# Conditioned S5 block: the second norm's scale and shift behind the turn, b2 in the residual

### Which function is being tuned?

```python
# y: 128 batches x 32 steps x 128 features, in float32; t: the condition
mod = t @ Wm + bm
shift_a, scale_a, gate_a, shift_ff, scale_ff, gate_ff = split(mod, 6)
y_mod = ln(y) * (1 + scale_a) + shift_a
y = y + gate_a * s5(y_mod)            # a linear recurrence over the 32 steps, plus D * y_mod
scale_c, shift_c = split(t @ Wc + bc, 2)
y_norm = ln(y) * (1 + scale_c) + shift_c
y_mod = y_norm * (1 + scale_ff) + shift_ff
h = gelu(y_mod @ W1 + b1)             # 128 -> 512
return y + gate_ff * (h @ W2 + b2)    # 512 -> 128
```

### What was edited?

The second norm's scale and shift for chunks 2 to 6 are applied by VectorE behind the turn, to the turned bank, with turned tables scale2T and shift2T; GpSimd's shift is gone. b2 leaves the output bank: gate_ff times b2 (ff_shift) is added to the residual y1 by GpSimd. Chunk 0 uses the split float32r hidden layer. ScalarE rounds v between its third and fourth gelu, and VectorE takes the low part ahead of the second statistics. Loads and the order of work on the engines are changed with it.

```diff
# VectorE
-            def scale_w(c):
-                dve.tensor_tensor(steps(w_part[:, s, :]), steps(n2[:, s, :]), over_steps(scale2), ALU.mult)
+            def scale_v(c):
+                dve.wait_ge(w_in_psum, c + 1)
...
+                dve.tensor_tensor(steps(p_t2[:, :]), steps(p_t2[:, :]), over_steps(scale2T), ALU.mult)
+            def shift_v(c):
+                dve.tensor_tensor(steps(v[:, c % 2, :]), steps(p_t2[:, :]), over_steps(shift2T), ALU.add)
...
             for i in range(1, NC):
...
+                    raw1(i + 4)
+                    state(i + 2, 0)
+                gate_ff_output(i - 1)
+                    state(i + 2, 1)
+                add_residual(i - 1)
+                    mean1(i + 4)
...
+                    scale_v(i + 1)
+                    shift_v(i + 1)
+                    gate_state(i + 2)
                     add_state(i + 2)
+                    low_v(i + 1)
                     raw2(i + 2)
                     mean2(i + 2)
                     scale_input(i + 3)
# GpSimd
-            def shift_w(c):
-                pool.tensor_tensor(steps(w[:, c % RING, :]), steps(w_part[:, c % RING, :]), over_steps(shift2), ALU.add)
+            def residual_with_bias(c):
+                pool.tensor_tensor(steps(y1_ff[:, c, :]), steps(y1[:, c, :]), over_steps(ff_shift), ALU.add)
# ScalarE
             for i in range(1, NC):
                 gelu(0, i)
                 gelu(1, i)
...
                 gelu(2, i)
-                gelu(3, i)
                 if i + 1 < NC:
                     high_v(i + 1)
+                gelu(3, i)
# TensorE
             def hidden(f, c):
...
-                if c == 0:
-                    pe.matmul(p_h[f % 2][:, :], w1_sb[:, tile], v_first[:, :], start=True, stop=True)
-                    return
...
-            def ff_bias(c):
-                    pe.matmul(ff_bank[:, part.start * D:part.stop * D].rearrange("p (s d) -> p s d", d=D), ones_r[:, :],
-                              b2_split[:, :].unsqueeze(1).to_broadcast([128, width, D]), start=True, stop=False)
...
-            pe.matmul(p_h[1][:, 2 * D:3 * D], ones[:, :], rows[:, 8 * D:9 * D], start=True, stop=True)
+            turn(p_h[1][:, 2 * D:3 * D], scale2[:, :], NB)
+            turn(p_h[1][:, 3 * D:4 * D], shift2[:, :], NB).then_inc(ff_tablesT_in_psum, 1)
...
             for i in range(1, NC - 1):
                 hidden(0, i)
                 hidden(1, i)
-                ff_bias(i)
+                if i == NC - 2:
+                    feed_forward(3, i - 1)
                     state_inputs(i + 2)
+                ff_bank_free(i)
                 feed_forward(0, i)
                     state_carried(i + 2)
                 feed_forward(1, i)
+                if i not in (1, NC - 2):
+                    turn_w(i + 1)
                     state_outputs(i + 2)
                 hidden(2, i)
+                if i in (1, NC - 2):
+                    turn_w(i + 1)
                 hidden(3, i)
...
+                feed_forward(2, i)
+                    turn_n(i + 3)
+                if i < NC - 3:
+                    feed_forward(3, i)
```

More of the change, by code:

```diff
@@ L58, in conditioned_s5_block @@
         wmod = sb("wmod", [D, 8 * D])
-        rows = sb("rows", [128, 9 * D])
+        rows = sb("rows", [128, 8 * D])
         ones = sb("ones", [128, 128])
@@ L74, in conditioned_s5_block @@
         w2_sb = sb("w2_sb", [D, NF, D])
[L75 to L78, removed]
+        b2_rows = sb("b2_rows", [128, D])
         scale1T = sb("scale1T", [D, NB])
@@ L99, in conditioned_s5_block @@
         gate_ff = sb("gate_ff", [NB, D])
+        scale2T = sb("scale2T", [D, NB])
+        shift2T = sb("shift2T", [D, NB])
         log_step_row = sb("log_step_row", [1, 4, P])
@@ L137, in conditioned_s5_block @@
         n2 = sb("n2", [NB, RING, CW])
-        w_part = sb("w_part", [NB, RING, CW])
-        w = sb("w", [NB, RING, CW])
-        v_first = sb("v_first", [D, CW])
+        w_part = sb("w_part", [NB, 3, CW])
+        w = sb("w", [NB, 3, CW])
+        v = sb("v", [D, 2, CW])
         v_hi = sb("v_hi", [D, RING, CW], F32R)
@@ L143, in conditioned_s5_block @@
         h = sb("h", [D, 2, NF, CW])
+        ff_shift = sb("ff_shift", [NB, D])
+        y1_ff = sb("y1_ff", [NB, NC, CW])
         y2 = sb("y2", [NB, NC, CW])
@@ L171, in conditioned_s5_block @@
         const_chain, ident_ready = sem("const_chain"), sem("ident_ready")
-        ones_ready, ones_r_ready, signs_ready = sem("ones_ready"), sem("ones_r_ready"), sem("signs_ready")
+        ones_ready, signs_ready = sem("ones_ready"), sem("signs_ready")
         rows_zeroed = sem("rows_zeroed")
@@ L192, in conditioned_s5_block @@
         w1_hi_ready, w1_split = sem("w1_hi_ready"), sem("w1_split")
-        b2_hi_ready, b2_split_ready = sem("b2_hi_ready"), sem("b2_split_ready")
         raw_ready, stats_ready = [sem("raw1_ready"), sem("raw2_ready")], [sem("stats1_ready"), sem("stats2_ready")]
@@ L204, in conditioned_s5_block @@
         w_part_ready, w_ready, w_in_psum = sem("w_part_ready"), sem("w_ready"), sem("w_in_psum")
+        ff_tablesT_in_psum, ff_tablesT_ready = sem("ff_tablesT_in_psum"), sem("ff_tablesT_ready")
+        v_scaled, v_ready = sem("v_scaled"), sem("v_ready")
         v_hi_ready, v_lo_ready = sem("v_hi_ready"), sem("v_lo_ready")
         w1_done, h_ready, w2_done = sem("w1_done"), sem("h_ready"), sem("w2_done")
+        ff_shift_ready, residual_ready = sem("ff_shift_ready"), sem("residual_ready")
         gated_ff_ready, y2_ready, stored = sem("gated_ff_ready"), sem("y2_ready"), sem("stored")
@@ L244, in _ @@
             load_x(2)
+            sp.dma_start(d_rows[:, :], D_diag.rearrange("(o n) -> o n", o=1).broadcast_to([128, D])).then_inc(d_landed, 16)
             sp.dma_start(w1_sb[:, :], W1).then_inc(w1_landed, 16)
             sp.dma_start(w2_sb[:, :, :], W2.rearrange("(f k) d -> k f d", k=D)).then_inc(w2_landed, 16)
-            for row in (0, 32):
-                sp.dma_start(b2_rows[row:row + 1, :], b2.rearrange("(o n) -> o n", o=1)).then_inc(b2_landed, 16)
+            sp.dma_start(b2_rows[:, :], b2.rearrange("(o n) -> o n", o=1).broadcast_to([128, D])).then_inc(b2_landed, 16)
             for c in range(3, NC):
@@ L344, in second_scale @@
                 pool.tensor_tensor(scale2[:, :], scale_c[:, :], scale_ff[:, :], ALU.mult).then_inc(modulation2_ready, 1)
+            def residual_with_bias(c):
+                pool.wait_ge(ff_shift_ready, 1)
+                pool.wait_ge(y1_ready, c + 1)
+                pool.tensor_tensor(steps(y1_ff[:, c, :]), steps(y1[:, c, :]), over_steps(ff_shift), ALU.add) \
+                    .then_inc(residual_ready, 1)
             def second_shift():
@@ L364, in skip_tables @@
                 pool.wait_ge(skip_parts_ready, 1)
+                pool.wait_ge(d_landed, 16)
                 pool.tensor_tensor(gate_d[:, :], gate_a[:, :], d_rows[:, :], ALU.mult).then_inc(table_chain, 1)
@@ L372, in _ @@
             pool.wait_ge(rows_zeroed, 1)
-            pool.dma_start(rows[0:1, 8 * D:9 * D], D_diag.rearrange("(o n) -> o n", o=1)).then_inc(d_landed, 16)
             pool.dma_start(rows[0:1, 6 * D:8 * D], bc.rearrange("(o n) -> o n", o=1)).then_inc(bc_landed, 16)
@@ L391, in _ @@
             rstd_of(0, 0)
-            pool.memset(ones_r[:, :].bitcast(F32), 1.0)
-            pool.memset(b2_split[:, :].bitcast(F32), 0.0).then_inc(ones_r_ready, 1)
             carry_matrices()
@@ L400, in _ @@
             pool.wait_ge(w_ready, 1)
+            low_w1()
             skip_tables()
             shift_x(2)
-            low_w1()
             rstd_of(0, 3)
@@ L408, in _ @@
             add_skip(2)
-            rstd_of(0, 4)
             shift_x(3)
@@ L412, in _ @@
             rstd_of(1, 2)
+            rstd_of(0, 4)
             add_skip(3)
@@ L417, in _ @@
                     add_skip(i + 2)
-                if i + 1 < NC - 1:
-                    shift_w(i + 1)
                 if i + 3 < NC:
                     shift_x(i + 3)
+                if i + 4 < NC:
+                    rstd_of(0, i + 4)
                 if i + 2 < NC:
                     rstd_of(1, i + 2)
-                if i + 4 < NC:
-                    rstd_of(0, i + 4)
+                residual_with_bias(i)
         @block.vector
@@ L564, in _ @@
                .then_inc(turned_ready, 1)
-            dve.scalar_tensor_tensor(c_minus_q_im, num_re, ratio_im, t2, ALU.mult, ALU.subtract).then_inc(q_ready, 1)
-            dve.scalar_tensor_tensor(c_q_re, num_re, ratio_re, t1, ALU.mult, ALU.add).then_inc(q_ready, 1)
             def multiply_by_q():
                 by_copy = [R, 2, R]
+                dve.scalar_tensor_tensor(c_minus_q_im, num_re, ratio_im, t2, ALU.mult, ALU.subtract).then_inc(q_ready, 1)
+                dve.scalar_tensor_tensor(c_q_re, num_re, ratio_re, t1, ALU.mult, ALU.add).then_inc(q_ready, 1)
                 dve.wait_ge(q_ready, 2)
@@ L575, in multiply_by_q @@
```

(182 more changed lines are left out.)

### What did one profiled run look like?

How to read it: one execution, slowest core, us unless ns; L and a number is a source line. 1 busy time by engine, 2 the same in 40 slices (tenths; PEclk the granted TensorE clock), 3 DMA queues, 4 the chain that set the end, 5 groups by cost and what they waited for, 6 DMA issues and landing times.

```text
span 102.8 us, 2051 instructions
## 1 busy us (share of the span) xinstructions
PE 97.7 (95%) x662; PEld 84.1 (82%) x662; DVE 76.6 (74%) x300; ACT 54.4 (53%) x121; POOL 66.1 (64%) x119
## 2 busy tenths in 40 slices
PE   5999999999999999999988999999999999999990
PEld 5896689696777989896968897989698988888880
DVE  5299978898999887799697949955984489807072
ACT  0612927892565274845954495469527362373600
POOL 2986496838994999588999897889789234000000
PEclk9999999999999999999999999999999999999999
DMA  1578990000000000200200020002001100020202
GB/s 29 153 226 233 258 357 26 6 0 3 0 0 0 0 13 0 102 0 0 102 0 0 6 102 0 0 23 85 0 0 64 38 0 0 10 102 0 102 26 77
DMA packets 4536, 5.51 MB, mean 54 GB/s; under 512 B 871, under 2 KB 2349, under 8 KB 4526
## 3 DMA queue, kind: packets, MB, share of 16 engines
q1 hardware_dynamic: 4108, 5.18, 15.5%
q10 hardware_dynamic: 290, 0.20, 0.8%
q0 software_dynamic: 128, 0.00, 0.1%
HBM read 3.29 MB, written 2.10 MB: 52 GB/s over the span
## 4 chain that ended last, share of the span: by engine, by line
PE 48%; POOL 24%; DVE 14%; issue 5%; ACT 5%; POOLq 0%; DVEq 0%
PE p_y L1024 16%; POOL rstd L287 8%; PE p_h L989 5%; PE p_t L873 5%; PE p_h L993 4%; PE p_h L990 4%; POOL skip_part L310 4%; ACT n L774 3%; POOL w L355 3%; POOL x_shifted L302 2%; PE p_bc L877 2%; DVE w_part L622 2%; DVE w L646 2%; DVE raw_stats L453 2%; POOL var_eps L281 2%
## 5 line engine op out<-in xcount | busy, mean ns | idle before, releaser
L799 ACT ACTIVATE h<-p_h,b_col 128x512 f32<-128x512 f32 x32 | 21.6, 687 | 24.2 <-PE p_h L993 21.3
L1024 PE MATMUL p_y<-w_sb,h 128*128 128x128 f32 x232 | 30.5, 276 | 0.0
L1024 PEld LDWEIGHTS p_y<-w_sb,h 128*128 128x128 f32 x232 | 28.2, 192 | 0.6 <-ACT h L799 0.3
L287 POOL TENSOR_TENSOR rstd<-var_eps,minus_half 128x4 f32<-128x4 f32 x16 | 16.7, 1045 | 0.3
L774 ACT ACTIVATE n<-x_sb,norm_bias,rstd 128x128 f32<-128x128 f32 x32 | 13.2, 487 | 4.4 <-POOL norm_bias L292 4.4
L989 PE MATMUL p_h<-v_hi,w_lo 128*128 128x512 f32 x28 | 12.3, 441 | 0.0
L993 PE MATMUL p_h<-v_lo,w_hi 128*128 128x512 f32 x28 | 11.1, 398 | 0.2 <-DVE v_lo L655 0.2
L990 PE MATMUL p_h<-v_hi,w_hi 128*128 128x512 f32 x28 | 11.0, 394 | 0.0
L596 DVE TENSOR_TENSOR z<-p_bc,shift_state 128x128 f32<-128x128 f32 x15 | 4.3, 286 | 8.2 <-PE p_bc L925 4.2
L355 POOL TENSOR_TENSOR w<-w_part,shift 128x512 f32<-128x512 f32 x5 | 6.4, 1289 | 4.6 <-DVE w_part L622 4.6
L319 POOL TENSOR_TENSOR skip<-skip_part,x_shifted 128x512 f32<-128x512 f32 x6 | 7.9, 1316 | 2.0 <-DVE w L646 1.3
(11 more groups left out here) (223 smaller groups left out, 203.4 us busy)
## 6 DMA issues: line engine op xcount, KB each, us to landing
x_sb<-in_x_dram SPq DMA_DIRECT2D x8, 256.0 KB, 5.0
out_dram<-y SPq DMA_DIRECT2D x7, 256.0 KB, 2.0
w_sb<-in_L_cond_W_dram SPq DMA_DIRECT2D x2, 256.0 KB, 5.2
wmod<-in_L_cond_Wm_dram SPq DMA_DIRECT2D x1, 256.0 KB, 3.4
out_dram<-y SPq DMA_DIRECT2D x4, 64.0 KB, 1.6
wmod<-in_L_cond_Wm_dram ACTq DMA_DIRECT2D x1, 128.0 KB, 2.5
wmod<-in_L_cond_Wc_dram SPq DMA_DIRECT2D x1, 128.0 KB, 3.6
cond_sb<-in_cond_dram ACTq DMA_DIRECT2D x1, 64.0 KB, 1.9
```

Source lines behind the costliest of these rows:

```text
L287: pool.tensor_tensor(rstd[k][:, c, :], var_eps[k][:, c, :], minus_half[:, :], ALU.pow) \
L799: nc.scalar.activation(h[:, c % 2, f, :], p_h[f % 2][:, :], ACT.Gelu_apprx_tanh, bias=b1_col[:, f:f + 1]).then_inc(h_ready, 1)
L1024: ins = pe.matmul(ff_bank[:, j * D:(j + 1) * D], h[:, c % 2, f, j * NB:(j + 1) * NB], w2_sb[:, f, :], start=False, stop=ends)
```

### What were the times without the change?

| | |
|---|---|
| time, median of 3 runs | 104.7 us (104.64 to 105.08) |
| profiled execution, its time | 104.53 us |
| its span in the profile | 102.8 us |
| busy: TensorE (PE) | 97.7 us, 95% |
| busy: VectorE (DVE) | 76.6 us, 74% |
| busy: GpSimd (POOL) | 66.1 us, 64% |
| busy: ScalarE (ACT) | 54.4 us, 53% |
| TensorE's granted clock | 1.0 of full speed throughout |

### What was predicted before the run?

TensorE was taken to bound the kernel where the change acts. 104.7 us less 2.1 plus 0.3, less a little idle time, gave 102.7 us, range 101.4 to 104.4.

### Faster or slower?

Slower: a run takes 2.9% more time than it did.

The changed kernel takes 109.18 us, median of 4 executions (107.2 to 109.85), against 104.84 us before. It is slower, and outside the forecast range. Its executions differ in the clock granted to TensorE (its mean over the span is 0.999 in the shortest, 0.984 in the next and 0.968 in the two longest), and the ratio of 1.0294, interval 1.0168 to 1.0419, is formed from the two with the highest clock, 107.2 and 108.66 us. The profiled execution took 109.7 us, its span is 108.0 us.

A forecast was written before the change was run, and what follows sets the result against it.

The forecast's parts named there:

- 2.1 us of TensorE's work gone: Bias matmuls, 1.6 us and a little, plus half of the first chunk's 1.0 us saving: about 2.1 us less.
- the count of what the change puts on the path: VectorE gains 0.35 us per chunk; the new pair nearly uses up 1.6 us of room before the state matmuls; 0.3 us charged.
- VectorE's longer chain: Two VectorE operations on the turned bank, 0.69 us each, move the gate and all behind it by over 1 us; 0.3 us charged.
- GpSimd trades its shift for a residual sum of the same size: On GpSimd, the removed shift of 1.29 us is replaced by a residual sum of the same size.
- Bias matmul: On TensorE, 0.23 us leaves in each of seven chunks, 1.6 us, and a little in the last.
- The waits for the shifted w: Small TensorE waits for the shifted w, which has left the path between norm and turn; may add a few tenths saved.
- First chunk: Its hidden layer takes 0.70 us per tile for 0.94, 1.0 us less over four tiles; half counted because of the start-up.
- the way to slower: VectorE's chain from turn to next input outlasts TensorE's round; five rounds lose 0.6 us each, giving 105.6 us; slower 0.12.

### Why was the prediction wrong?

The prediction was 102.7 us: 2.1 us of TensorE's work gone, 0.3 us charged for VectorE. Measured were 109.18 us against 104.84.

**The step that failed is the count of what the change puts on the path.** The prediction put 0.3 us there, for VectorE's longer chain. It looked at the rounds of chunks 2 to 6 and said that GpSimd trades its shift for a residual sum of the same size. The size held, 1.28 us against 1.29. What was left out is the end: chunk 7, whose second norm VectorE does alone. There TensorE waits 3.6 us for w, in the changed kernel and not before. This wait, with the fall of the clock behind it, is the main cause of the outcome: with both of its parts undone the kernel took 103.83 us, against 107.2 to 109.85 us with them. The runs separate the parts.

*The order on VectorE.* The norm of chunk 7 stood first in the round of chunk 6. It now stands behind the gate and the residual of chunk 5, which wait for TensorE's last output step (put off into that round) and for GpSimd's sum. With the norm alone put first again the kernel took 105.83 us.

*GpSimd's sums beside the norm.* The norm's operations read two tiles from SBUF each, and so do the sums. Four operations of the norm take 1.13 us with GpSimd quiet, 2.54 us beside the sums in the changed kernel, and 4.10 us where they lie beside three sums (3.81 us) from start to end. Besides, the residual ahead of the norm waited 0.99 us for a sum. With the three last sums alone moved into an earlier gap of GpSimd, which takes away both, the kernel took 105.19 us. With the norm put first and the sums moved it took 103.83 us, ratio 0.9905, and TensorE no longer waited there.

*The clock behind the wait.* In the profiled execution TensorE is idle for 3.6 us; its granted clock falls in that time and is 0.50 (1.2 GHz) for about 5 us of the work that follows; its hidden matmuls start 0.42 us apart instead of 0.23. Executions of the changed kernel with a mean clock of 0.999 and 0.968 took 107.2 and 109.7 us: the fall costs some 2.5 us more. With the sums moved, alone or together with the norm, all ten executions had a clock of 1.0.

**Bias matmul, 1.6 us over seven chunks: gone from TensorE, but not won in the rounds.** Four rounds, from the first hidden matmul of chunk 1 to that of chunk 5, took 40.43 us before and 40.50 us in the changed kernel, though four bias matmuls were gone. In the old order the turn of w lay between the last hidden tile and the third output step, and hid the gelu that this step needs. The change moved that turn ahead, so TensorE's weight loads wait 0.52 us for the gelu in a round; over the whole kernel they waited 0.3 us for it before, and 3.1 us in the changed one. With the norm of chunk 7 put first, and another turn put into that place, the round of chunk 3 fell from 9.77 to 9.54 us, the four rounds from 40.53 to 39.81 us, and the time by 0.7%. So most of the 0.23 us per round were there, and a new wait took them. The waits for the shifted w, which were to add a few tenths, did go: weight loads had waited 1.9 us for it before. Without the wait at the end the change is worth 0.9 us (104.73 before to 103.83), about half of the 2.1 less 0.3 that were forecast; in the traces, from the first hidden matmul to the end of the span, it is 1.3 us (78.2 to 76.9).

**First chunk, half of the 1.0 us that its hidden layer saves: about right.** From its first hidden matmul to that of chunk 1 it took 11.64 us before and 10.82 after. That is 0.82 us, and 0.23 us of it is the bias matmul of this chunk, so 0.6 us are left for the hidden layer.

**VectorE's longer chain, 0.3 us, and the way to slower: did not happen.** As the way to slower the prediction named VectorE's chain from the turn to the next input, outlasting TensorE's round, at 105.6 us. In the round of chunk 4 of the changed kernel the scaling of the next input ended at 77.12 (76.46 and 0.66), and the state matmuls that use it were due at 77.83, a round of 9.77 us behind 68.06: 0.7 us of room were left. With another turn put between, the round got shorter, so this chain did not set it. One wait of TensorE for VectorE is new, 0.5 us for a state tile z in the round of chunk 1, where the new pair does not stand ahead of it; no run was made for it. The kernel became slower, but by another mechanism than the one that was named.

### What carries over to other kernels?

Read a change of order at the rounds that are exceptions, the first and the last, and not only at the steady one: for each wait of the engine that bounds the kernel, follow who now stands ahead of the instruction that ends it. When work moves to another place on an engine off the critical path, look at what runs beside it there; here operations of VectorE with both inputs in SBUF took as long as those of GpSimd next to them, several times their own duration. A mean over a group can hide this, so look at its spread as well. And when an instruction leaves the bounding engine, see what it or its neighbours were hiding before counting its time as won.

### What did the runs show of the hardware?

VectorE's operations with two SBUF inputs advanced at GpSimd's pace where they ran beside its sums. With the norm of chunk 7 put first on VectorE, three sums of GpSimd started at 87.55, 88.78 and 90.06 us, and no sum of that run took more than 1.32 us. Of the four operations of the norm's shift the first three each started just behind one of the sums and took 1.28 to 1.36 us; the fourth, behind the last sum, took 0.34. Here it was VectorE that lost. Operations with one input in PSUM were not touched: the scaling and the shift of the turned bank took 0.70 us and 0.69 us at 71.82 and 72.55 in the changed kernel, while GpSimd ran from 71.31 to 73.84. With the sums moved both engines lost: the low part of v, read from two SBUF tiles beside the sums, took 0.93 us instead of 0.69, and 0.95 us with the norm put first as well, where the longest sum took 1.74 us.

The trace of the kernel before shows the same. Its scale of w_part reads two SBUF tiles, and the 1.03 us that the prediction took for it is a mean over 0.68 to 1.53 us; the long one started behind an operation of GpSimd, the short one had none beside it until its end.

```profile
70.72 1.27 POOL L319 TENSOR_TENSOR skip<-skip_part,x_shifted 128x512 f32<-128x512 f32 x1 [0.17 <-POOL skip_part L310]
71.01 1.53 DVE L622 TENSOR_TENSOR w_part<-n,scale 128x512 f32<-128x512 f32 x1
...
81.02 0.68 DVE L622 TENSOR_TENSOR w_part<-n,scale 128x512 f32<-128x512 f32 x1
```

The Trainium skill, "SBUF — State Buffer", section "Who interferes with whom", states this as a rule: a VectorE instruction with two SBUF inputs contends with a GpSimd instruction that reads SBUF. By the section "SBUF: two separate sides" of that page of the Trainium skill, whichever of the two starts first keeps the shared ports for the whole instruction. The traces agree: 4.10 us for 1.14 us of work beside three sums of 1.27 us, started just behind each of them.

What stays open: why the clock falls at the wait in one execution of the changed kernel and hardly in another. A mean clock of 0.984 or less was found in three of four executions of the changed kernel, with its wait of 3.6 us. With waits of 2.4 us in their traces, it was found in one of four with the norm put first, and in six of ten with another turn of TensorE put between hidden tile and output step as well. With a wait of 1.33 us or none, it was found in none of ten. Only in the changed kernel does a trace show where the clock fell, and no run was made for it.
